# A decoder layer with an expert feed-forward: two down-projection groups of the next tile moved ahead of the current tile's weights

## The edit

On TensorE, groups 0 and 1 of tile t + 1 run ahead of the weights of tile t, for t = 0, 1 and 2. The loop over the groups of tiles 1 to 3 then starts with group 2. No other engine's program changes.

```diff
@@ -1525,6 +1525,7 @@
         NH, NW = NC // 4, P // 16
         BEFORE_NUMBERS, EARLY, BY_COPY = 6, 7, 4
         BEFORE_PICKS = 8
+        AHEAD = 2
         WPARTS = 3
         TH, AW = 4, 2
 
@@ -1616,7 +1617,8 @@
             key_scores(1)
             for t in range(QTILES):
                 for g in range(NH):
-                    hidden(t, g)
+                    if t == 0 or g >= AHEAD:
+                        hidden(t, g)
                     if g == picks_after(t):
                         if t > 0:
                             result(t - 1, range(BEFORE_PICKS))
@@ -1625,6 +1627,9 @@
                     key_scores(t + 2)
                 if t > 0:
                     result(t - 1, range(BEFORE_PICKS, NC))
+                if t + 1 < QTILES:
+                    for g in range(AHEAD):
+                        hidden(t + 1, g)
                 weights(t)
             result(QTILES - 1)
 
```

## What the kernel has to compute

```python
def _L0_ffn_ref(x, norm_w, wq, keys, expert_down, expert_up):
    x_norm = x * inv * norm_w
    q = (x_norm @ wq).reshape(B, T, HEADS, 2, DIM_KEY)
    sim = jnp.einsum('bthpd,hkpd->pbthk', q, keys)
    s1, i1 = jax.lax.top_k(sim[0], K)
    s2, i2 = jax.lax.top_k(sim[1], K)
    ...
    final_scores, pk = jax.lax.top_k(all_scores, K)
    final_idx = jnp.take_along_axis(all_idx, pk, axis=-1)
    wd = expert_down[final_idx]
    wu = expert_up[final_idx]
    hidden = jnp.einsum('btd,bthkd->bthk', x_norm, wd)
    hidden = jax.nn.gelu(hidden, approximate=False)
    hidden = hidden * jax.nn.relu(final_scores)
    out = jnp.einsum('bthk,bthkd->btd', hidden, wu)
    return out
```

## Where the time went without the edit

| what | value |
|---|---|
| time, median of 3 runs (range) | 585.86 us (584.99 to 588.99) |
| the profiled execution's own time | 582.99 us |
| its span on the slowest core, core 1 | 581.2 us |
| spans of all cores | 579.3 to 581.2 us |
| TensorE busy, share of the span | 522.1 us, 90% |
| VectorE busy | 478.1 us, 82% |
| ScalarE busy | 368.0 us, 63% |
| GpSimd busy | 153.2 us, 26% |
| start of the expert stage's matmuls | 382.11 us |
| granted clock, 432 to 461 us, 461 to 476 us and 476 to 503 us | 1.00 in each |

### Its profile

One profiled execution on the slowest core, in us unless ns is written; L12 is line 12 of the kernel. 1 busy time (PEld: TensorE's weight loads), 2 busy tenths in 40 slices (PEclk: granted clock), 3 DMA queues, 4 the chain that ended last, 5 costly groups with the idle time before them and its releaser, 6 DMA issues. The chain is left out here.

```text
span 581.2 us, 11873 instructions; the slowest of 8 cores (579.3 to 581.2 us)
## 1 busy us (share of the span) xinstructions
PE 522.1 (90%) x4318; PEld 441.2 (76%) x4318; DVE 478.1 (82%) x1599; ACT 368.0 (63%) x686; POOL 153.2 (26%) x172
## 2 busy tenths in 40 slices
PE   2899999999999999999978998579399999789978
PEld 1477888878888788878757887458398899679966
DVE  5768888898889988897766946789999999999860
ACT  3348888878888788878625464044973972872840
POOL 3133333333333333334042000010170061071040
PEclk9999999999999999999987978579799999979979
DMA  7332221211111121138159200000000000000000
GB/s 181 107 84 50 42 41 42 42 39 34 38 37 34 37 42 41 33 82 235 71 178 339 103 1 2 0 1 2 2 3 1 2 13 2 1 12 1 2 12 9
DMA packets 19766, 29.05 MB, mean 50 GB/s; under 512 B 6396, under 2 KB 14332, under 8 KB 19324
## 3 DMA queue, kind: packets, MB, share of 16 engines
q1 hardware_dynamic: 19708, 28.30, 18.6%
HBM read 18.72 MB, written 1.05 MB: 34 GB/s over the span
## 5 line engine op out<-in xcount | busy, mean ns | idle before, releaser
L298 PE MATMUL b_ps_s<-g_trig_r,b_uv 128*128 128x512 f32 x384 | 112.2, 400 | 0.6 <-DVE g_room L607 0.6
L534 DVE CUSTOM_DVE_ANT_0 b_sx<-b_ps_s,b_odd 128x512 f32<-128x512 f32 x128 | 83.3, 688 | 27.9 <-ACT b_odd L427 26.3
L444 ACT CAST b_pT<-b_ps_t 128x512 fp32r<-128x512 f32 x128 | 68.9, 591 | 31.0 <-PE b_ps_t L309 30.8
L571 DVE TENSOR_TENSOR b_pT<-b_ps_t,b_pT 128x512 fp32r<-128x512 f32 x128 | 81.9, 681 | 1.7 <-ACT b_pT L444 1.7
L435 ACT ACTIVATE b_probs<-b_sx,b_nmax 128x1024 f32<-128x1024 f32 x64 | 74.0, 1156 | 11.2 <-DVE b_nmax L538 10.8
L298 PEld LDWEIGHTS b_ps_s<-g_trig_r,b_uv 128*128 128x128 f32 x384 | 67.6, 189 | 12.0 <-DVE g_room L607 1.0
L324 PE MATMUL b_ps_o<-b_pT,g_vr 128*128 128x512 f32 x256 | 69.6, 395 | 1.1 <-DVE b_pT L571 0.7
L309 PE MATMUL b_ps_t<-g_ident,b_probs 128*128 128x128 f32 x512 | 66.6, 273 | 3.2 <-ACT b_probs L435 3.1
L309 PEld LDWEIGHTS b_ps_t<-g_ident,b_probs 128*128 128x128 f32 x512 | 59.3, 141 | 13.4 <-ACT b_probs L435 5.8
L1838 POOL TENSOR_TENSOR g_bench<-g_room,g_bench 128x512 f32<-128x512 f32 x28 | 39.1, 1434 | 107.7 <-ACT g_bench L1683 107.5
L1563 PE MATMUL f_ps_h<-g_xrT,g_dn 128*128 128x128 f32 x512 | 59.1, 276 | 1.4 <-ACT g_room L1675 1.4
(11 more groups left out here) (234 smaller groups left out, 886.6 us busy)
## 6 DMA issues: line engine op xcount, KB each, us to landing
g_ks<-g_room SPq DMA_DIRECT2D x64, 64.0 KB, 2.3
g_dn<-in_f_dnT_dram SPq DMA_DIRECT2D x1, 4096.0 KB, 18.6
g_up<-in_f_up_dram SPq DMA_DIRECT2D x1, 4096.0 KB, 29.9
g_qv<-g_km SPq DMA_DIRECT2D x64, 32.0 KB
g_bench<-in_f_wqT_dram SPq DMA_DIRECT2D x1, 2048.0 KB, 11.0
a_x<-in_x_dram SPq DMA_DIRECT2D x4, 256.0 KB, 4.8
g_qu<-g_xrT SPq DMA_DIRECT2D x32, 32.0 KB, 2.0
g_qu<-g_x SPq DMA_DIRECT2D x32, 32.0 KB, 2.0
```

The lines of the kernel that those rows point to most:

```text
L298: nc.tensor.matmul(ps_s[:, s % 2, w, :], uv[:, u, pu, w, q], trig_r[:, pt, w, :], start=(n == 0), stop=False)
L444: nc.scalar.copy(pT[:, h % 2, 0, 4 * g:4 * g + 4, i * P:(i + 1) * P], ps_t[:, g, :].rearrange("p (j n) -> p j n", j=4)).then_inc(hi_done, 1)
L534: nc.vector.tensor_tensor_reduce(out=sx[:, s % 2, n * PAIRS:(n + 1) * PAIRS], in0=ps_s[:, s % 2, 0, :], in1=odd[:, s % 2, :], scale=1.0, s ...
L571: nc.vector.tensor_tensor(pT[:, h % 2, 1, at[0], at[1]], ps_t[:, g, :].rearrange("p (j n) -> p j n", j=4), pT[:, h % 2, 0, at[0], at[1]].b ...
```

## On the chip

The kernel now needs 0.88% more time.

The kernel became slower: 593.38 us median of 13 runs (589.71 to 623.97) against 585.02 us of the kernel before in the same runs (583.52 to 589.07). The ratio of the comparable runs is 1.0088, 95% interval 1.0060 to 1.0116, which is 3.5 to 6.8 us, best 5.1 us. In many runs, of the kernel before too, some cores had a lower mean granted clock (mostly 0.90 to 0.92) than the others (0.93 to 0.96) and took longer: the ratios leave out the runs that this lengthened most, and the stage times of the experiments are of the other cores of the profiled execution.

The account below looks back on a forecast made before the run. The limit was taken to change hands within each expert-stage tile. Tile 0 adds 0; tile 2's 2.3 us delay carries into tile 3 as +2.3, perhaps 2.0: 585.86 + 2.2 = 588.1 us, range 585.6 to 590.8.

Parts of the forecast that it names:

- late weights: Expert stage: tile 1's weights slip by 3.8 us, the products with them; tile 2's group 2 starts some 3.6 us late.
- no cost from the clock: The granted clock was 1.00 where the weights slip, so nothing was expected from it.
- the prediction's sum for tile 2: Tile 2's first two weight groups: TensorE needs 3.6 + 3.8 = 7.4 us against 0.54 and 4.59 idle: 2.3 late.
- No gain at any hand-over: Behind the weights: group 2 waits for group 0's GELU, so 3.82 us pass in any case, now empty.
- On tile 0 the weights didn't slip: Tile 0: the moved groups go into 8.55 us of idle time ahead of the third weight group; cost 0.
- the rejected case: Tile 1's copies and products make up the slip, tile 2's idle time takes the rest: no loss, 585.9 us.

## Looking back

### Why the prediction had the direction and missed most of the cost

The prediction was a loss of 2.2 us, by late weights, with no cost from the clock. The kernel lost 5.1 us (interval 3.5 to 6.8). The ratio of 1.0088 makes 590.2 us of the 585.02 before, just inside the predicted 585.6 to 590.8. That is luck: the range was drawn around late weights, and most of the loss came from what the prediction had put at nothing.

**The main cause.** The move turned the 3.8 us behind the weights, in which TensorE had computed two groups, into idle time of 3.3 to 3.9 us. After it TensorE ran at half clock (granted 0.50 to 0.64 over the first 4.00 us), and the next six groups took 12.3 to 13.8 us instead of 10.98. Of the 6.4 us that the expert stage lost, 5.3 went away when the idle stretches alone were filled with matmuls whose results nobody used (stage 203.2 us with the change, 197.9 filled, 196.8 before; the filled stage is that of four cores; the other four had a granted clock of 0.81 over some 110 us of it and took 209.2 to 211.1). With the groups moved at the last hand-over alone, where that delays no weights, the move cost 2.9 us with the stretch empty and 0.3 with it filled, which is within the spread of the cores before.

**The step that failed.** The prediction said that the granted clock was 1.00 in the stretch that slips, and so expected nothing from it. That was the clock of the old order, in which the two groups kept TensorE at work there. The same text had found that the move "leaves that stretch empty", and did not go on to ask what the idle time does to the matmuls behind it. The kernel before hides it in its times: 288 weight matmuls that followed 8.55 and 4.59 us of idle time took 8.00 and 8.14 us, and 288 that followed none 8.01. The granted clock was 0.72 and 0.65 against 1.00. The clock had fallen, but these matmuls of 32 columns hardly show it: 2.00 us at a granted 0.50 held 76 of them, 26.3 ns each, and 2.00 us at 1.00 held 82, 24.4 ns each. The `hidden` groups are made of fp32 matmuls of 128 columns, and they show it: 10.98 us over 96 is 114 ns at full clock, and 18 of them took 3.99 us, 222 ns each, at half. So the move put new idle time ahead of work that feels the clock, where before it stood mostly ahead of work that hardly does.

The Trainium skill, page "TensorE: Matmul & The Clock Gate", section "Back-to-back issue gap", puts matmuls of 1 to 64 columns at full clock at one issue floor of about 25 ns, and the gap between matmuls of N columns at the lower clock at N / 1.2 ns, which for 32 columns makes an estimate of 26.7 ns. By that rule short matmuls lose little at half clock; the trace agrees, with 24.4 and 26.3 ns.

**The slip of the weights** was in the right direction, and sized at twice what it cost. The prediction had tile 2's six groups start 3.6 us late and 2.3 us reach the end. With the stretches filled, so that the clock holds, they started 2.7 us late (97.0 against 94.3 us into the stage, medians) and 1.1 us reached the end; with the groups moved at the middle hand-over alone and nothing filled they started 2.5 us late. Part of the 3.6 us fell away in waits that were there before: 0.2 to 1.2 us ahead of these six groups and, on four of the eight cores, some 0.6 us within tile 1's weights. With 2.7 in place of 3.6 the prediction's sum for tile 2, 2.7 + 3.8 us of demand less 5.13 us of idle time, gives 1.4, near the 1.1 measured; but with the stretches filled 0.3 to 1.5 us of idle time ahead of the last 288 weight matmuls was still left, so the terms are not each shown.

**What held.** No gain at any hand-over: group 2 of the next tile waits for the GELU of group 0, and that for GpSimd's last product, whichever place the two groups have. At the last hand-over one more wait lies there: ScalarE first casts the numbers of tile 3's picks, which come from VectorE. GpSimd's last product ended at 530.10 us, and the GELU started at 530.43, right behind that cast. On tile 0 the weights didn't slip, as the groups fitted into idle time. And the rejected case, that tile 1's copies make up the whole slip, did not come true, as the late start of tile 2's six groups shows.

**What stays open.** Moved alone, the first hand-over cost 0.9 us and the middle one 1.7, less than their six groups lost (1.4 to 2.6 and 1.4 to 2.9 us); that the rest went into pauses and waits of tiles 1 and 2 is read from the start times there and was not tested apart. The stage times are of one profiled execution of each kernel. Whether filled idle time would pay in the whole kernel is open as well: with the stretches filled the whole kernel took 1.0188 of the time before, and whether the filling brings on the 0.81 of those four cores was not tested.

### What to carry to other kernels

Before moving work out of a stretch, ask which instructions follow the gap that it leaves. Idle time on TensorE was cheap here ahead of short matmuls that take nearly the same time at either clock (26.3 and 24.4 ns), and dear ahead of longer ones (222 and 114 ns): 3.3 to 3.9 us of it cost up to 2.9 us besides. A granted clock read from the old order holds only while the work that kept it up stays where it is, and a busy share of 100% hides a halved clock: compare the time of the same matmuls.

### What the runs showed of the hardware

After idle times of nearly the same length the clock fell on some cores and held on others. With one group moved, idle times of 2.80 to 2.94 us ahead of the last tile's six groups were followed by 10.98 us on five cores (after 2.85 to 2.88) and by 12.6 to 13.9 us on three (after 2.80, 2.91 and 2.94). Idle times of 1.3 to 2.0 us were followed by full clock on all eight cores, and those of 3.3 to 3.9 us, with two groups moved, by a lower one on all eight. The cost of one such fall was 1.4 to 2.9 us of TensorE time over 96 matmuls.
